# The end of the second attention: the last low output weights on VectorE, two banks for the last transposes, and the last turn in two halves

## The diff under test

Three things. `wo_low` of the last group goes from GpSimd, after its last step, to VectorE, at the end of steps 29 and 30, as for the other groups; `out` now waits for the first piece before its first half and for the second piece before its second. The transpose of head 29 goes to the bank `t` (head 31 keeps its scores bank), so heads 28, 29 and 30 no longer share one bank, and the transposes of heads 29 and 30 wait for the head two back and no longer for the one before. And in the last turn, the second context product, the copy of it, the heads, their high and low parts and the output go by halves of two heads each, with the free banks `proj0` and `proj1` for the second halves.

```diff
--- before.py
+++ after.py
@@ -867,7 +867,17 @@
             return (proj + mbank)[m % 4] if m < LEAD else proj[m % 2]
 
         def pt_bank(n):
-            return ptbank if n < HEADS - 1 else sbank[n % 2 - 1]
+            return sbank[n % 2 - 1] if n == HEADS - 1 else tbank if n >= HEADS - G and n % 2 else ptbank
+
+        LAST, HALF = TURNS - 1, G // 2 * S
+
+        def heads_bank(i, j):
+            return (mbank[0], j) if i < LAST or j < G // 2 else (proj[0], j - G // 2)
+
+        def heads_parts(i):
+            if i < LAST:
+                return ((slice(0, G), mbank[0][:, 0:G * S]),)
+            return ((slice(0, G // 2), mbank[0][:, 0:HALF]), (slice(G // 2, G), proj[0][:, 0:HALF]))
 
         def unit_tbank(m):
             return ptbank if m < FIRST_Q and m % 2 else tbank
@@ -969,8 +979,6 @@
                     root_of(n + LEAD)
                 if 8 <= n < 16:
                     adapter_piece(n - 8)
-            for i in range(2):
-                wo_low(pool, NG - 1, i)
             pool.wait_ge(b_split, 16)
 
         @block.scalar
@@ -1017,13 +1025,15 @@
 
             def mix1(i):
 
+                cols = G * S if i < LAST else HALF
                 act.wait_ge(mixes, CT * i + 2)
-                act.activation(mixT[:, 1, :], mbank[1][:, 0:G * S], ACT.Copy).then_inc(mix1_out, 1)
+                act.activation(mixT[:, 1, 0:cols], mbank[1][:, 0:cols], ACT.Copy).then_inc(mix1_out, 1)
 
             def heads_hi(i):
 
-                act.wait_ge(heads_out, i + 1)
-                act.activation(oT[0][:, :, :].bitcast(FP32R), mbank[0][:, 0:G * S].rearrange("p (h s) -> p h s", h=G), ACT.Copy).then_inc(o_hi, 1)
+                for half, (heads, src) in enumerate(heads_parts(i)):
+                    act.wait_ge(heads_out, i + half + 1)
+                    act.activation(oT[0][:, heads, :].bitcast(FP32R), src.rearrange("p (h s) -> p h s", s=S), ACT.Copy).then_inc(o_hi, 1)
 
             def slot_hi(w, loaded, arrived, g, tiles, done):
 
@@ -1164,12 +1174,16 @@
 
                 dve.wait_ge(mixes, CT * i + 1)
                 dve.tensor_copy(mixT[:, 0, :], mbank[0][:, 0:G * S]).then_inc(mix0_out, 1)
+                if i == LAST:
+                    dve.wait_ge(mixes, CT * i + 3)
+                    dve.tensor_copy(mixT[:, 1, HALF:], proj[1][:, 0:HALF]).then_inc(mix0_out, 1)
 
             def heads_lo(i):
 
-                dve.wait_ge(o_hi, i + 1)
-                dve.tensor_tensor(oT[1][:, :, :].bitcast(FP32R), mbank[0][:, 0:G * S].rearrange("p (h s) -> p h s", h=G), oT[0][:, :, :],
-                                  ALU.subtract).then_inc(o_out, 1)
+                for half, (heads, src) in enumerate(heads_parts(i)):
+                    dve.wait_ge(o_hi, i + half + 1)
+                    dve.tensor_tensor(oT[1][:, heads, :].bitcast(FP32R), src.rearrange("p (h s) -> p h s", s=S), oT[0][:, heads, :],
+                                      ALU.subtract).then_inc(o_out, 1)
 
             def x_out(i):
 
@@ -1306,7 +1320,7 @@
                         slot_lo(wk, wk_rows, (wk_hi, g - 1), g, slice(0, CT), wk_split)
                     if g >= 2 and n - wq_at(g) in (1, 2):
                         slot_lo(wq, wq_rows, (wq_hi, 2 * (g - 2) + n - wq_at(g)), g, half_of(DT, n - wq_at(g) - 1), wq_split)
-                    if g < NG - 1 and n - g * B * G in (5, 6):
+                    if n - g * B * G in (5, 6):
                         wo_low(dve, g, n - g * B * G - 5)
             dve.wait_ge(x_done, TURNS)
 
@@ -1362,7 +1376,7 @@
 
                 pe.wait_ge(pnorms, n + 1)
                 if 0 < n < HEADS - 1:
-                    pe.wait_ge(pt_out, n)
+                    pe.wait_ge(pt_out, n if n <= HEADS - G else n - 1)
                 for t in range(KT):
                     ins = pe.transpose(pt_bank(n)[0:KR, t * S:(t + 1) * S], probs[:, n % 4, t * KR:(t + 1) * KR], ident[0:S, 0:S])
                 ins.then_inc(pts, 1)
@@ -1374,11 +1388,19 @@
                     pe.wait_ge(o_out, i)
                 if i < B:
                     pe.wait_ge(tok_split, i + 1)
-                for c in range(CT):
-                    if c and i:
-                        pe.wait_ge(x_done, i)
-                    product(mbank[c][:, 0:G * S], [([x[:, i % B, t, c * P:(c + 1) * P] for x in ctx_tok],
-                                                   [p[:, t, :, :].rearrange("p g s -> p (g s)") for p in probsT]) for t in range(KT)]).then_inc(mixes, 1)
+                def mixed(bank_, c, heads):
+                    width = (heads.stop - heads.start) * S
+                    product(bank_[:, 0:width], [([x[:, i % B, t, c * P:(c + 1) * P] for x in ctx_tok],
+                                                 [p[:, t, heads, :].rearrange("p g s -> p (g s)") for p in probsT]) for t in range(KT)]).then_inc(mixes, 1)
+
+                mixed(mbank[0], 0, slice(0, G))
+                if i:
+                    pe.wait_ge(x_done, i)
+                if i < LAST:
+                    mixed(mbank[1], 1, slice(0, G))
+                else:
+                    mixed(mbank[1], 1, slice(0, G // 2))
+                    mixed(proj[1], 1, slice(G // 2, G))
 
             def head_values(i):
 
@@ -1388,8 +1410,12 @@
                 if i % B == 0:
                     pe.wait_ge(wv_in, 16 * g + 16)
                 for j in range(G):
+                    if i == LAST and j == G // 2:
+                        ins.then_inc(heads_out, 1)
+                        pe.wait_ge(mix0_out, i + 2)
+                    bank_, k = heads_bank(i, j)
                     for c in range(CT):
-                        ins = pe.matmul(mbank[0][:, j * S:(j + 1) * S], wv[:, c, j * HD1:(j + 1) * HD1],
+                        ins = pe.matmul(bank_[:, k * S:(k + 1) * S], wv[:, c, j * HD1:(j + 1) * HD1],
                                         mixT[:, c, j * S:(j + 1) * S], start=c == 0, stop=c == CT - 1)
                 ins.then_inc(heads_out, 1)
 
@@ -1398,8 +1424,10 @@
                 g = i // B
                 if half == 0:
                     pe.wait_ge(o_out, i + 1)
-                    if i % B == 0:
-                        pe.wait_ge(wo_split, 2 * g + 2)
+                if i % B == 0:
+                    pe.wait_ge(wo_split, 2 * g + half + 1)
+                if i == LAST and half:
+                    pe.wait_ge(o_out, i + 2)
                 for j in range(half * G // 2, (half + 1) * G // 2):
                     ins = product(mbank[1][0:S, :], [([o[:, j, :] for o in oT], [w[:, j, :] for w in wo])], begun=j > 0, more=j < G - 1)
                 if half:
```

## What the kernel has to compute

```python
def _L1_xattn_ref(hidden_states, encoder_hidden_states, Wq, Wk, Wv, Wo, gq, gk):
    ...
    q = (hidden_states @ Wq).reshape(B, Sq, H, D)
    k = (encoder_hidden_states @ Wk).reshape(B, Skv, H, D)
    v = (encoder_hidden_states @ Wv).reshape(B, Skv, H, D)
    q = rmsnorm(q, gq)
    k = rmsnorm(k, gk)
    scores = jnp.einsum('bqhd,bkhd->bhqk', q, k) * scale
    attn = jax.nn.softmax(scores, axis=-1)
    out = jnp.einsum('bhqk,bkhd->bqhd', attn, v)
    out = out.reshape(B, Sq, H * D)
    return out @ Wo
...
x = x + _L1_xattn_ref(_layernorm(x, axis=-1), ctx_1024, ...)
x = x + _L1_ffn_ref(_layernorm(x, axis=-1), ...)
```

## The kernel as it stood

| | us |
|---|---|
| median of the runs | 381.16 (381.02 to 381.33) |
| the profiled execution's own time | 381.88 |
| its span on core 6, the slowest (the other cores: 375.9 to 379.5) | 380.0 |
| TensorE busy in that span | 348.4 (92%) |
| VectorE busy | 254.6 (67%) |
| ScalarE busy | 203.0 (53%) |
| GpSimd busy | 138.1 (36%) |

### Its profile

The page is one execution under the profiler, slowest core; times in us unless marked ns, Lnnn a source line. Parts: engine busy times, 40 slices in busy tenths (PEclk is TensorE's granted clock), DMA queues, the critical chain, the costliest instruction groups (busy, mean ns, idle before and its releaser), DMA issues. The chain is left out here.

```text
span 380.0 us, 6180 instructions; the slowest of 8 cores (375.9 to 380.0 us)
## 1 busy us (share of the span) xinstructions
PE 348.4 (92%) x2095; PEld 271.9 (72%) x2095; DVE 254.6 (67%) x621; ACT 203.0 (53%) x703; POOL 138.1 (36%) x165
## 2 busy tenths in 40 slices
PE   7698898899979988989999999999997779999996
PEld 6234454555658766878888878888876669999974
DVE  0576899747946876659776686658576267898600
ACT  1024776956855756658566774656343133575300
POOL 1034168599314563314555382223022041600000
PEclk9699999999989999999999999999998999999999
DMA  4982994000000007300810030103089244000000
GB/s 99 318 247 51 271 237 89 0 3 1 2 1 2 1 2 216 116 2 3 272 59 2 0 113 0 55 2 111 3 230 336 85 119 180 1 2 3 0 24 26
DMA packets 17171, 31.16 MB, mean 82 GB/s; under 512 B 4722, under 2 KB 5234, under 8 KB 17140
## 3 DMA queue, kind: packets, MB, share of 16 engines
q1 hardware_dynamic: 16372, 30.13, 27.1%
q10 hardware_dynamic: 768, 0.63, 0.9%
HBM read 30.24 MB, written 0.46 MB: 81 GB/s over the span
## 5 line engine op out<-in xcount | busy, mean ns | idle before, releaser
L942 POOL TENSOR_TENSOR a_msq<-a_msq,a_eps 125x4 f32<-125x4 f32 (+1 forms) x32 | 11.2, 352 | 78.5 <-ACT a_squares L984 78.5
L944 POOL TENSOR_TENSOR a_root<-a_msq,neg_half 125x4 f32<-125x4 f32 (+1 forms) x32 | 38.5, 1202 | 2.5
L984 ACT ACTIVATE a_squares<-a_proj 125x128 bf16<-125x128 f32 (+1 forms) x112 | 29.5, 288 | 8.2 <-PE a_proj L1319 8.2
L1015 ACT ACTIVATE a_probsT_hi<-a_pt 125x336 fp32r<-125x336 f32 x31 | 14.5, 468 | 28.4 <-PE a_m L1319 24.5
L1160 DVE TENSOR_TENSOR a_probsT_lo<-a_pt,a_probsT_hi 125x336 fp32r<-125x336 f32 x31 | 15.5, 500 | 21.2 <-ACT a_probsT_hi L1015 21.2
L984 ACT ACTIVATION_READ_ACCUMULATOR a_squares<-a_proj 125x1 f32 (+1 forms) x112 | 24.4, 220 | 0.0
L1129 DVE TENSOR_TENSOR a_kn<-a_proj,a_root 125x512 f32<-125x512 f32 (+1 forms) x28 | 19.2, 687 | 7.0 <-POOL a_root L944 6.5
L1006 ACT ACTIVATE a_probs<-a_s,a_nmax 112x375 f32<-112x375 f32 x32 | 18.7, 584 | 7.7 <-DVE a_nmax L1148 7.6
L1148 DVE TENSOR_REDUCE a_nmax<-a_s 112x1 f32<-112x375 f32 x32 | 17.3, 541 | 6.2 <-PE a_s L1319 6.1
L660 PEld LDWEIGHTS a_pt<-ident,a_probs 112*125 112x125 f32 x84 | 12.6, 187 | 12.3 <-issue 4.6
L1367 PE MATMUL a_pt<-ident,a_probs 112*125 112x112 f32 x93 | 15.8, 279 | 4.3 <-DVE a_probsT_lo L1160 4.3
(11 more groups left out here) (413 smaller groups left out, 1142.0 us busy)
## 6 DMA issues: line engine op xcount, KB each, us to landing
pre_wq_loaded<-in_L_xattn_Wq SPq DMA_DIRECT2D x4, 1024.0 KB, 9.1
a_wo_loaded<-in_L_xattn_Wo SPq DMA_DIRECT2D x4, 1024.0 KB, 8.9
pre_late_w_gate_loaded<-in_L_ffn_W_gate SPq DMA_DIRECT2D x1, 2752.0 KB, 14.9
pre_late_w_up_loaded<-in_L_ffn_W_up SPq DMA_DIRECT2D x1, 2752.0 KB, 22.0
f_w_down_loaded<-in_L_ffn_W_down SPq DMA_DIRECT2D x1, 2560.0 KB, 11.2
pre_wk_loaded<-in_L_xattn_Wk SPq DMA_DIRECT2D x4, 512.0 KB, 5.9
a_wv<-in_L_xattn_Wv SPq DMA_DIRECT2D x4, 512.0 KB, 4.6
a_wq<-in_L_xattn_Wq SPq DMA_DIRECT2D x1, 1024.0 KB, 13.8
```

The costliest lines, as they stand in the source:

```text
L944: pool.tensor_tensor(root[0:rows, m % 4, :], msq[0:rows, m % 4, :], neg_half[0:rows, :].broadcast_to([rows, G]), ALU.pow).then_inc(roots, 1)
L984: ins = act.activation(squares[0:rows, m % 4, cols], unit_bank(m)[0:rows, cols], ACT.Square, scale=SCALE, accum_out=msq[0:rows, m % 4, j:j ...
L1015: act.activation(probsT[0][:, :, n % G, :].bitcast(FP32R), pt_bank(n)[0:KR, 0:KT * S].rearrange("p (t s) -> p t s", t=KT), ACT.Copy).then_ ...
```

## Forecast, written ahead of the run

TensorE was taken to bound the kernel, at 92% of the span, but to stand still at the end of the second attention. 0.6 + 0.7 + 1.9 = 3.2 us less gave 378.0 us, range 376.8 to 379.5.

## Measured

The kernel now needs 1.0% less time.

| | before | after |
|---|---|---|
| median of the runs, us | 381.16 (381.02 to 381.33) | 377.70 (377.39 to 378.11) |
| ratio, with its 95% interval | | 0.990 (0.9885 to 0.9915) |
| span of the slowest core in the profiled execution, us | 380.0 (core 6) | 375.5 (core 7) |
| other cores' spans, us | 375.9 to 379.5 | 372.7 to 375.1 |
| cores with a granted clock below 1.00 between 285 and 295 us | 5 of 8 | 0 of 8 |

The change makes the kernel about 3.5 us faster by the medians, and 3.8 us (3.2 to 4.4) by the ratio. A ratio is not the quotient of the two medians given, so the two can differ by some tenths of a microsecond.

The account below looks back on a forecast made before the run.

Parts of the forecast that it names:

- The new banks for the transposes: End of the second attention: freed transposes fill idle time but shorten no other link, since the heads await the mixture's copy.
- The middle: End of the second attention, TensorE waiting for VectorE's slow normalisation: moving the low weights gains 0.4 to 0.8 us, 0.6 summed.
- The clock: Slower cores, 291 to 295 us: with less idle time ahead, the dip goes on some; 0.7 us, uncertain, may only move.
- The tail: Last turn of the second attention: by halves, TensorE's waits for copy and heads' parts nearly go; net gain 1.9 us.
- The sum passed through: All gains lie before the engines' meeting and the FFN's chain starts with x, so the full 3.2 us reaches the time.

## Afterwards

### Why the prediction held, and which of its terms was mis-sized

**The main cause of the result.** Two things of about equal weight. The last turn in halves takes 2.06 us off the path from the last context product to the last addition to x, and alone it made the kernel 1.8 us faster (ratio 0.9954; 2.2 us by the medians). Taking the last low weights off GpSimd ends the stall of VectorE's normalisation beside it (2.39 us instead of 0.42); alone that made the kernel 1.4 us faster (ratio 0.9962; 1.9 us by the medians). On the slowest core it took 2.39 us off the path, of which 1.55 us are TensorE's clock, which no longer falls, and 0.84 us the shorter chain itself. The new banks for the transposes, alone, bring nothing (ratio 1.0011). The full change measured 377.70 us against 378.0 forecast, inside the range of 376.8 to 379.5.

**The middle, forecast at 0.6 us (0.4 to 0.8), measured at 0.83.** The prediction read that the normalisation is slow while GpSimd subtracts, that the change gives back about 2.0 us there and puts 1.22 us of low weights in front. Right: 2.39 less 0.42 saved, less 1.21 spent, is 0.76, and the output product of the last but one turn began 0.83 us earlier. That GpSimd's neighbourhood and not its lateness is the cause was only argued then; it is shown by the run in which GpSimd repeats the subtraction for nobody: 0.42 us became 1.85, and 2.5 us of the gain went. In that run, and in the kernel before, the normalisation ends 0.2 us behind GpSimd's instruction, wherever it began. That is what the Trainium skill states in "SBUF — State Buffer", section "Who interferes with whom": VectorE and GpSimd share one pair of ports, `tensor_scalar` can take it in its fast modes, and whoever comes second "fully blocks" for the whole instruction of the other. The traces agree in the main: GpSimd's 2.35 us subtraction began 0.17 us first, and the normalisation took 2.39 us. That it ends 0.2 us behind GpSimd, where it takes 0.42 us alone, means that not all of its own time came after the wait.

The page also says that a VectorE instruction with two SBUF inputs contends with a GpSimd instruction that reads SBUF. The run with the added work agrees: GpSimd's subtraction took 2.95 us beside VectorE's own low weights, and 2.40 us for the piece that ran beside no such instruction.

**The clock, forecast at 0.7 us and called uncertain, measured at 1.55 us on the slowest core and 1.4 us in the timed runs.** This is the term that was mis-sized. Its mechanism was right: the low clock from 285 to 295 us followed the idle time ahead of it. The prediction held that the low clock would go on some cores and might only move. It went on all five that had it, and did not come back before 345 us on any. Filling the idle time of the kernel before with five useless products, with the chain of waits as long as before, removed it just as well and made the kernel 1.4 us faster (ratio 0.9964, 0.8 to 1.9 us). The Trainium skill, in "TensorE: Matmul & The Clock Gate", section "What's actually happening", says that the gate passes all or half of the pulses by how busy TensorE has been lately; the fillers agree, since they changed nothing but that.

Why it was mis-sized: the prediction itself read 1.7 us lost on a core at 0.57, and the table of granted clocks shows 0.57 to 0.61 on the three slowest cores. The time is that of the slowest core, so the low clock counts nearly in full if it goes on all of them, and hardly at all if one keeps it. The 0.7 us lay between these two and rested on no row. What decided was how much of the idle time had to go: with the low weights moved and nothing else, the wait of 1.41 us ahead of the transposes of head 30 became 0.58 us, and no core had the low clock any more.

**The tail, forecast at 1.9 us, measured at 2.06.** Both waits went, 0.73 us for the mixture's copy and 1.29 us for the heads' parts, together with most of the issue time around them, and the split products cost 0.2 us more, all as said. The prediction's own figures, 0.73 + 1.29 + 0.4 - 0.2, add up to 2.2 us; its 1.9 us allowed 0.3 us for what would be left of the waits, which no row gave, and the 2.06 us lie between. The price of 224 columns came from another phase of the same kernel (0.11 us per matmul) and held: 18 of them took 2.00 us.

**The new banks for the transposes, forecast to bring nothing,** since the heads behind them still wait for the copy of the mixture: right. With that part alone the heads waited 0.84 us for the copy, and the output product behind them began no earlier than before.

**The sum passed through, and the total was in part luck.** The next phase starts behind the meeting of the engines, and from the last addition to x to the end of the span both traces take 74.1 us. Up to there the path on the slowest core's trace is 0.83 + 1.55 + 2.06 = 4.44 us shorter, against 3.2 forecast, but the timed runs gained only 3.5 us (3.8 by the ratio). Two things that the prediction did not have make up most of the difference. The profiled execution of the kernel before was a long one: its slowest span was 380.0 us, where timed runs of that kernel, in the later comparisons, had 379.5 on average; the kernel after had 375.5 and 375.6. And the time outside the span was 1.9 us before and 2.1 to 2.2 us after, for which nothing here gives a reason. So the forecast came near the median although its term for the clock was less than half of what was measured, because the whole came out lower than its parts.

**Left open.** With the low weights on VectorE alone, the path on the slowest core shrank by 2.39 us and the slowest core's span by 2.3 us (379.5 to 377.2, means of the timed runs), but the device time by 1.9 us in the means of the same runs, and by 1.4 us (0.9 to 2.0) by the ratio. The 0.4 us between 2.3 and 1.9 are time outside the span, 2.3 us instead of 1.9, for which nothing here gives a reason. The tail in halves alone and the low weights alone give 0.9954 x 0.9962 = 0.9916, with the banks 0.9927, against 0.9900 together; the intervals do not exclude that they simply add, as their gains on the slowest core's path do to 0.01 us.

Which idle time brings the clock down is not settled either. In the kernel before, all eight cores show the same two waits, 0.72 and 1.41 us with the heads between them, and only five show the low clock. In the tail of the same kernel waits of 0.73 and 1.29 us stand around the same heads, and behind them no core shows it. With the new banks alone the waits are 0.84, 0.91 and 0.36 us, and seven cores show it. What tells these cases apart was not looked into.

### What to carry to other kernels

Work given to an idle GpSimd is not free where VectorE runs instructions such as this normalisation, which reads and writes SBUF, the on-chip memory that GpSimd reads too: look for a VectorE instruction that takes several times its usual time and ends just behind a GpSimd one, and compare that with what the work would cost on VectorE at a place where nothing waits. Where TensorE idles a little before a dense stretch, read the granted clock of the stretch behind it on every core; the idle time can cost more there than it does itself, and filler products that fit into the wait show whether that is so. At the end of a phase, where nothing else is left to overlap, cut the last chain in halves if there is a free bank for the second half and the matmuls do not get dearer per column.

### What the runs showed of the hardware that was not expected

- Of the waits of TensorE ahead of the low clock none was longer than 1.51 us. It came on 5 and 6 of 8 cores behind waits of 0.72 and 1.41 us with two microseconds of heads between them, and on 7 cores behind waits of 0.84, 0.91 and 0.36 us; with 1.29 us of the second wait filled, or the second wait at 0.58 us, no core had it.
- The blocking goes both ways within 3 us: VectorE's two-input subtraction stretched GpSimd's from 2.35 to 2.95 us, and that in turn stretched VectorE's next normalisation from 0.42 to 1.85 us.
- A filler product of 128 columns in FP32 is two matmuls in the trace and costs 0.11 us for each of them (20 took 2.41 us, 10 took 1.29 us, so ten more cost 1.12 us).
